# The second block of the own rows comes through ScalarE's queue instead of SyncE's

## The edit

SyncE no longer issues the transfer of the second own block. ScalarE issues it as its first instruction, onto its own queue, ahead of its wait for the constant and of its first activation. The semaphore and all other steps are the same.

```diff
--- before.py
+++ after.py
@@ -53,7 +53,7 @@
 
 
 STEPS = {
-    "sp": [("x", 0), ("x", 1), ("cs",), ("w", 0), ("w", 1), ("load", 0), ("x_other",), ("load", 3), ("load", 1),
+    "sp": [("x", 0), ("cs",), ("w", 0), ("w", 1), ("load", 0), ("x_other",), ("load", 3), ("load", 1),
            ("load", 4), ("load", 6), ("load", 7), ("load", 2), ("load", 9), ("load", 12), ("load", 13), ("load", 10),
            ("load", 15), ("load", 19), ("load", 18), ("load", 22), ("load", 25), ("load", 24), ("load", 16), ("load", 8),
            ("load", 21), ("load", 23), ("load", 14), ("load", 28), ("load", 5), ("load", 17), ("load", 11), ("load", 27),
@@ -325,8 +325,7 @@
         def _(sp):
             for name, *at in STEPS["sp"]:
                 if name == "x":
-                    b = at[0]
-                    sp.dma_start(xs[:, b, :], x[:, b, :]).then_inc(own_in[b], 16)
+                    sp.dma_start(xs[:, 0, :], x[:, 0, :]).then_inc(own_in[0], 16)
                 elif name == "x_other":
                     sp.dma_start(xs[:, OB:KB, :], x[:, OB:KB, :]).then_inc(other_in, 16)
                 elif name == "cs":
@@ -393,6 +392,7 @@
 
         @block.scalar
         def _(act):
+            nc.scalar.dma_start(xs[:, 1, :], x[:, 1, :]).then_inc(own_in[1], 16)
 
             act.wait_ge(fixed, 1)
             nc.scalar.activation(first_exp[:], mhalf[:], ACT.Exp)
```

## The program it belongs to

```python
xn = _layernorm(x, axis=-1)                          # x: 4 x 512 x 256, f32
qkv = xn @ w_attn                                    # 16 query heads of 16, one key and one value head
q, k = q * cos + rotate_half(q) * sin, k * cos + rotate_half(k) * sin
attn = softmax(q @ k.T * 16 ** -0.5) @ v
routing, chosen = top_k(softmax(xn @ gate_kernel), 8)     # renormalised over the 8
inter = silu(xn_sorted @ gate_proj[e]) * (xn_sorted @ up_proj[e])
x = x + attn @ w_out + sum(routing * (inter @ down_proj[e]))
```

## Where the time went without the edit

| | before |
|---|---|
| median of 3 runs | 110.89 us (110.99, 103.63, 110.89) |
| profiled execution, its own time | 103.77 us |
| its span, slowest core (core 7) | 102.2 us |
| spans of the other cores | 100.6 to 101.2 us |
| granted TensorE clock, core 7 / core 2 | 0.979 / 1.000 |
| PE busy | 94.2 us (92%) |
| DVE, ACT, POOL busy | 71.0, 62.0, 58.9 us |
| expert weights | 36 transfers of 256 KB |

### One profiled run, no edit

How to read it: one execution, slowest core, us unless ns; L and a number is a source line. 1 busy time by engine, 2 the same in 40 slices (tenths; PEclk the granted TensorE clock), 3 DMA queues, 4 the chain that set the end, 5 groups by cost and what they waited for, 6 DMA issues and landing times.

```text
span 102.2 us, 2601 instructions; the slowest of 8 cores (100.6 to 102.2 us)
## 1 busy us (share of the span) xinstructions
PE 94.2 (92%) x740; PEld 84.1 (82%) x740; DVE 71.0 (70%) x127; ACT 62.0 (61%) x109; POOL 58.9 (58%) x61
## 2 busy tenths in 40 slices
PE   3957999889999999989999999999999999999970
PEld 3945999789799799879868999779999897679960
DVE  4358659998899999998039997789961380425660
ACT  5014297867386698869986792745997929510300
POOL 5056849705997929935799369940519849060000
PEclk9997599999999999999999999999999999999998
DMA  0889999963433353495334790000000000000003
GB/s 22 116 226 340 278 260 334 325 213 100 112 103 109 128 168 91 136 229 172 105 107 95 116 297 18 0 0 0 6 0 0 0 0 6 0 0 0 0 6 106
DMA packets 6493, 11.05 MB, mean 108 GB/s; under 512 B 720, under 2 KB 1616, under 8 KB 6480
## 3 DMA queue, kind: packets, MB, share of 16 engines
q1 hardware_dynamic: 6480, 10.88, 38.4%
HBM read 10.62 MB, written 0.26 MB: 106 GB/s over the span
## 4 chain that ended last, share of the span: by engine, by line
PE 74%; DMA 7%; DVE 6%; issue 4%; SPq 4%; ACT 1%; DVEq 0%; ACTq 0%
PE ffn L674 27%; PE acc L649 17%; PE ring L767 8%; PE ring L776 8%; PE ring L786 7%; DMA raw<-experts 7%; PE ring L756 4%; SPq L344 2%; PE ffn L829 1%; DVE sg L618 1%; DVE qa L594 1%; PE ring L795 1%; SPq L336 1%; SPq L329 1%; DVE e_lo L299 1%
## 5 line engine op out<-in xcount | busy, mean ns | idle before, releaser
L299 POOL TENSOR_TENSOR e_lo<-raw,e_hi 128x512 fp32r<-128x512 f32 x19 | 25.5, 1359 | 8.9 <-ACT e_hi L418 8.9
L594 DVE TENSOR_REDUCE qa<-ring 128x2 fp32r<-128x1024 f32 x16 | 19.4, 1221 | 3.6 <-PE ring L767 3.4
L418 ACT ACTIVATE e_hi<-raw 128x512 fp32r<-128x512 f32 x36 | 21.5, 625 | 0.3 <-DMA raw<-experts 0.3
L674 PE MATMUL ffn<-x_hi,e_hi 128*128 128x256 f32 x96 | 19.9, 288 | 0.0
L474 ACT ACTIVATE probs<-ring 128x1024 f32<-128x1024 f32 x16 | 16.3, 1026 | 5.7 <-PE ring L776 5.6
L674 PE MATMUL ffn<-x_hi,e_lo 128*128 128x256 f32 x96 | 19.3, 282 | 0.0
L674 PE MATMUL ffn<-x_lo,e_hi 128*128 128x256 f32 x96 | 19.2, 281 | 0.0
L299 DVE TENSOR_TENSOR e_lo<-raw,e_hi 128x512 fp32r<-128x512 f32 x17 | 16.9, 998 | 2.1 <-ACT e_hi L418 2.1
L312 POOL TENSOR_TENSOR hid<-gu,wb 128x512 f32<-128x512 f32 x10 | 13.6, 1367 | 8.1 <-DVE h_lo L317 6.1
L674 PEld LDWEIGHTS ffn<-x_hi,e_hi 128*128 128x128 f32 x96 | 15.6, 189 | 1.2
L674 PEld LDWEIGHTS ffn<-x_hi,e_lo 128*128 128x128 f32 x96 | 14.7, 188 | 0.3 <-issue 0.2
(11 more groups left out here) (111 smaller groups left out, 137.7 us busy)
## 6 DMA issues: line engine op xcount, KB each, us to landing
raw<-experts SPq DMA_DIRECT2D x36, 256.0 KB, 4.4
w_raw<-w_proj SPq DMA_DIRECT2D x2, 160.0 KB, 4.9
xs<-x SPq DMA_DIRECT2D x2, 128.0 KB, 3.5
xs<-x SPq DMA_DIRECT2D x1, 256.0 KB, 5.4
wo_raw<-w_out SPq DMA_DIRECT2D x1, 256.0 KB, 5.4
out<-xs SPq DMA_DIRECT2D x2, 128.0 KB, 2.0
cs<-cos_sin SPq DMA_DIRECT2D x1, 64.0 KB, 3.8
```

Source lines behind the costliest of these rows:

```text
L299: on.tensor_tensor(e_lo[:, home, :], raw[:, RAW_HOME[k][0], :], e_hi[:, home, :].bitcast(F32), ALU.subtract).then_inc(done, 1)
L418: nc.scalar.activation(e_hi[:, home, :], raw[:, raw_home, :], ACT.Copy).then_inc(hi_done, 1)
L594: nc.vector.tensor_reduce(qa[:, b, head:head + 2, M_AT].bitcast(F32R), scores, AX.X, ALU.max, negate=True).then_inc(ring_by_dve, 1)
L674: mm = pe.matmul(dst, weights[:, c], half[:, c, :], start=part == 0 and c == 0, stop=part == 2 and c == DC - 1)
```

## Timing with the edit

Slower: a run takes 1.1% more time than it did.

| | before | after |
|---|---|---|
| median | 110.42 us (6 runs) | 111.16 us (6 runs) |
| lowest run | 103.63 us | 104.71 us |
| ratio, after to before | | 1.0112, 95% interval 1.0083 to 1.0142 |
| cores 0 to 5 of the profiled execution | 100.6 to 101.2 us | 99.9 to 102.5 us |

The changed kernel came out 1.1% slower.

What follows compares the result with a forecast made beforehand. TensorE was taken to bound the kernel from 27 us on, with savings in the first 13 us only starting its dense stretch earlier. The sum was 103.6 less 0.4, giving 103.2 us, between 102.5 and 111.0 us.

Steps and rivals of the forecast that it cites:

- the front: First 13 us, where own rows are normalised; savings there pass on only as an earlier start of the dense TensorE stretch.
- the sum: Whole kernel: 103.6 less 0.4 gives 103.2 us, leaving out shorter TensorE gaps on the slowest core.
- the way to the other side: Start of kernel: first block late from sharing engines, wider gap before first transposes, lower clock; about 104.6 us.
- the upper level: Whole kernel: 110.9 us, where two of three earlier times lay; both kernels were said to be able to show it.
- the gain: End of kernel: the 0.4 us taken off in the forecast, from 0.3 to 0.5 us put as reaching the end.

## Review

### Why the prediction was wrong

Forecast was a small gain, 103.2 us or 0.4% less than before at like runs, between 102.5 and 111.0 us; the changed kernel was measured 1.1% slower, with a median of 111.16 us, and in 23 runs against 59 it was 0.39 ± 0.14 us (0.4%) slower. The order of size was right and the sign wrong; that the size came out near is luck, since its source, the earlier issue, gave nothing.

**The main cause of the measured outcome.** The change brings no data in earlier and delays the block that is needed first. The two own blocks, issued at the same moment on two queues, share the transfer engines. In four profiles of kernels that issue them so, the first block landed at 4.30 us and the second at 4.51 us (mean of 8 cores each); in the two profiles with the old order on one queue, at 3.54 and 4.57 us. So the first lost 0.76 us and the second gained 0.06 us. The projection weights, issued 0.45 us earlier, landed at 6.40 instead of 6.41 us. A late first block costs time once it is late enough: over the 62 undisturbed cores of all profiles, the 41 whose first transposes started before 7.0 us had a mean span of 100.96 us, and the 21 others 102.43 us; 18 of these 21 were granted only 0.50 to 0.71 of TensorE's clock from 9.4 to 13 us, against 1 of the 41, but the three late ones at full clock were no faster, so how much the clock takes is not parted from the delay. Issuing both blocks at once put 11 of 30 cores among the late ones, the old front 3 of 16. With nothing changed but the first block issued behind the second on the one queue, the first block landed at 4.74 us and the kernel took 105.13 ± 0.02 us, 0.95 ± 0.15 us more than before in the same session.

The size of the loss is small and its parts stay open. On the mean span of a core, against the kernel before in the same sessions, the changed kernel loses 0.28 ± 0.08 us. Its new front with an idle wait more on SyncE, which puts the end of the kernel back as it was, loses 0.25 ± 0.09 us. The old front with one instruction less on SyncE (and, for that, the last two expert loads in the other order) loses 0.27 ± 0.09 us: with the shorter program, the last landing came 2.45 us after the last result instead of 2.30 us (mean of four profiles each). Each alone thus costs as much as both together, which these runs don't explain. The rest of the recorded 1.1% is best taken as scatter of the slowest core, since two runs stand there on either side, and the kernel before alone ranged from 102.73 to 105.59 us.

Point by point:

- *From 27 us on TensorE bounds the kernel, and the front is only passed on.* Right but for the clock and the end. From the start of the first scores to the end of the span it took 75.43 us before, 75.43 us in a repetition of the changed kernel and 75.42 us in the one with the idle wait; in the profile of the result it was 75.77 us (cores 0 to 5), the excess being the end.
- *Everything behind the second block is issued 0.45 us earlier, and what reaches the end of this is 0.3 to 0.5 us.* This is the step that failed. The issue came earlier as said (the table at 1.51 instead of 1.96 us), and the table landed 0.61 us earlier, but nothing waited for it. The weights landed 0.01 us earlier and the first six expert pieces 0.07 to 0.29 us earlier. The forecast took the time of issue for what sets the landing, although the bytes ahead of the weights were the same and the trace of before showed the transfer engines of core 7 busy for 0.96 of the time from 5.6 to 9.4 us. Between 4 and 5 us, ahead of that, they were busy for 0.41 to 1.17 of the time by core, so what holds the weights back there is not shown. The Trainium skill, "DMA: Bandwidth & Descriptors", section "Rules for kernel authors", says that spreading transfers over several issuing engines does not help, as they run on the same 16 engines and interleave, and saves only the issue time. For the weights this trace agrees: issued 0.45 us earlier, they were copied 0.01 us earlier.
- *The first block may land 0.1 to 0.3 us later.* Mis-sized: its statistics started 0.55 us later in the profile of the result and 0.88 us later (4.44 us) in that of a repetition. This term stood in the text but not in the sum.
- *The second block's statistics can start up to 0.59 us earlier.* True of core 7, from which it was read (5.66 to 4.70 us). But core 7 was the exception: on cores 1, 3, 4 and 5 of before the second statistics did not wait at all. Over the eight cores they started at 4.71 us before and at 5.04 us after, because the first ones go ahead of them on VectorE; and over four profiles the second block itself landed no earlier than it used to (4.51 against 4.57 us).
- *The first block lands later, the gap ahead of the transposes widens on more cores, the clock falls there, and the kernel takes 104.6 us.* This was given as the way to the other side and left out of the sum, and it is what was seen. In the profile of the result core 3 idled 1.43 us on TensorE ahead of the first transposes and was then granted 0.67 of its clock. Its price, about 1 us, was near for a late core (1.47 us in the mean), but too high for the kernel, since some cores are late before the change as well (1 of 8 in its profile).
- *Nothing was said of the end of the kernel*, since its source had not changed. Its timing had: the first output left 0.09 instead of 0.46 us after its result, and the last one landed later.
- *The range.* It was said to reach from the sum to the upper level less the gain, which is 103.2 to 110.5 us; 102.5 and 111.0 us were given without a source. And where it called the transfers saturated from 5.6 us on, core 7 shows shares of 0.96 and 1.04 up to 13 us, but 0.51 from 27 to 60 us.

One run speaks against a loss at the front. With both blocks still issued at once, but the table, the weights and the expert pieces held back by half of the 0.45 us, and SyncE's program thereby of the old length, the kernel took 104.04 ± 0.11 us, the time of before, with its first block landing at 4.28 us in the profile. The kernel with the idle wait, which does not hold them back, was at 104.21 ± 0.12 us, 0.17 ± 0.16 us above it. Whether the earlier issue of the weights and expert pieces costs something by itself is open.

### What to carry to other kernels

A transfer that is waited for first is best left the transfer engines to itself: here a second queue delayed the first block by 0.76 us and brought the second in 0.06 us earlier. An earlier issue is not an earlier landing; ask what is queued ahead. A small delay can cost nothing on most cores and its full length and more on a few, and the slowest core sets the time. On eight cores read every core before sizing a wait, since the slowest one shows exceptions; and look at the end of the kernel too, as one instruction less on SyncE shifted its output issues.

### What the runs showed of the hardware that was not expected

- In the four profiles of kernels that issue the two first transfers at the same moment (about 1.06 us) on two queues, the first packet left at 2.55 to 2.75 us on 9 of 32 cores, and at 2.04 to 2.19 us on the other 23. With all on one queue (24 core profiles), or with the second queue's issue 0.3 us later (8), it never left after 2.14 us. Those nine cores had a mean span of 102.0 us, the other cores of the four profiles (without the two disturbed ones) 101.15 us. What holds the packets back is not shown.
- One instruction more or less on SyncE moves a gap: 81 recorded instructions put 0.83 to 0.84 us between the output issues in all four kernels that have them, 82 put 0.45 to 0.46 us there in all four. It is the first issue that moves: it starts 0.09 us after its result with 81 and 0.45 to 0.46 us after it with 82, while the second starts 0.33 to 0.35 us after its own with either (without the two disturbed cores). So a pause of 0.37 us lies ahead of the first issue with 82 and behind it with 81. From the last result to the last landing it took 2.66, 2.43, 2.46 and 2.31 us with 81 (2.45 us on average over the cores) and 2.31, 2.33, 2.29 and 2.26 us with 82, so in one profile of the changed kernel nothing was lost. That a fetch of instructions lies behind it is argued, not shown: in the packet records an 8 KB packet of an instruction queue left 0.18 to 0.64 us after the start of the second output issue with 82 and 0.55 to 1.03 us after it with 81, where the output's own packets are under way; on the core with 3.64 us it took 1.80 us. The Trainium skill, "Runtime: NRT & Kernel Launch", section "Instruction fetch mechanics", calls the cost of crossing a block of instructions mostly hidden. Here, if it is that, 0.15 us of it is not (2.45 less 2.30 us), and at the very end there is no work to hide it.
